# Top-k attention masks: GpSimd's compare without its multiply, seven masks of ten instead of eight, and shift rows ahead of a group's last mask

**Profiler page.** One profiled execution on the slowest core, in us unless ns is written; L12 is line 12 of the kernel. 1 busy time (PEld: TensorE's weight loads), 2 busy tenths in 40 slices (PEclk: granted clock), 3 DMA queues, 4 the chain that ended last, 5 costly groups with the idle time before them and its releaser, 6 DMA issues. The chain is left out here.

```text
span 40310.6 us, 614016 instructions
## 1 busy us (share of the span) xinstructions
PE 27108.1 (67%) x190808; PEld 12212.7 (30%) x190809; DVE 28327.6 (70%) x143544; ACT 22973.2 (57%) x28833; POOL 29043.0 (72%) x8112
## 2 busy tenths in 40 slices
PE   4547676666767667767357677777766777674399
PEld 4533232222323223333123233333332333231122
DVE  5657777777777777777667777777777777775611
ACT  1126676666767667766147576676665677663111
POOL 0019898887989889989049799999887899893000
PEclk7778888888888888888578888888888888886555
DMA  0010000000000000000110000000000000001100
GB/s 36 8 51 5 5 5 4 4 4 4 5 5 5 5 4 5 5 5 5 51 49 5 4 5 5 5 5 5 5 4 4 5 5 5 4 5 42 54 10 6
DMA packets 133118, 454.22 MB, mean 11 GB/s; under 512 B 29244, under 2 KB 85444, under 8 KB 111240
## 3 DMA queue, kind: packets, MB, share of 16 engines
q1 hardware_dynamic: 129256, 410.72, 3.0%
HBM read 244.71 MB, written 165.93 MB: 10 GB/s over the span
## 5 line engine op out<-in xcount | busy, mean ns | idle before, releaser
L227 POOL TENSOR_SCALAR Z<-S,M 128x3136 uint8<-128x3136 f32 (+1 forms) x2560 | 27776.2, 10858 | 3040.0 <-PE banks L331 1566.8
L505 DVE MAX8 C<-S 128x8 f32<-128x112 f32 x89600 | 18926.4, 267 | 5649.5 <-ACT S L416 4731.4
L416 ACT COPY S<-banks 128x896 f32<-128x896 f32 (+1 forms) x12800 | 10267.6, 821 | 4207.1 <-DVE C L505 2113.7
L446 ACT ACTIVATE W<-banks 128x1024 f32<-128x1024 f32 (+1 forms) x9524 | 9792.7, 1029 | 2418.9 <-PE banks L331 2356.6
L284 PE MATMUL banks<-K,Q 96*128 96x448 bf16 x22400 | 6636.9, 374 | 3350.3 <-ACT S L416 1904.3
L322 PE MATMUL banks<-Q,K 99*128 99x512 bf16 (+2 forms) x22550 | 6575.4, 377 | 2202.5 <-ACT S L416 1652.1
L367 PE MATMUL banks<-W,V 128*32 128x512 f32 (+1 forms) x45100 | 7008.6, 599 | 109.0 <-ACT W L449 79.0
L331 PE MATMUL banks<-NEG,Z 128*128 128x128 bf16 (+3 forms) x64350 | 6388.8, 225 | 0.0
L331 PEld LDWEIGHTS banks<-NEG,Z 128*128 128x128 fp8e4 (+1 forms) x64350 | 5183.4, 102 | 2143.1 <-issue 423.2
L322 PEld LDWEIGHTS banks<-Q,K 99*128 99x128 bf16 (+1 forms) x22550 | 1709.8, 101 | 7054.7 <-ACT S L416 3699.2
L331 PE MATMUL banks<-NEG,ZA 128*128 128x128 bf16 (+1 forms) x16100 | 3636.4, 226 | 0.0
(11 more groups left out here) (204 smaller groups left out, 22330.1 us busy)
## 6 DMA issues: line engine op xcount, KB each, us to landing
q<-ln_o SPq DMA_DIRECT2D x20, 1568.0 KB, 5.1
ln_x<-y SPq DMA_DIRECT2D x16, 1568.0 KB, 6.0
K<-k_parts SPq DMA_DIRECT2D x130, 147.0 KB
Q<-q_parts SPq DMA_DIRECT2D x130, 147.0 KB
q_parts<-pj_parts SPq DMA_DIRECT2D x24, 784.0 KB, 4.7
k_parts<-pj_parts SPq DMA_DIRECT2D x24, 784.0 KB, 7.8
V<-v_rows SPq DMA_DIRECT2D x130, 112.5 KB, 7.4
v_rows<-pj_vt SPq DMA_DIRECT2D x8, 1800.0 KB, 11.8
```

What stands on the lines that cost most here:

```text
L227: pool.tensor_scalar(mask_at(tile)[0:rows, :].bitcast(U8), m.S[0:rows, slot(tile), :], m.M8[0:rows, side(i), t, 31:32], ONE, ALU.is_lt, AL ...
L416: act.copy(m.S[0:rows, slot(tile), at:at + CW * w].rearrange("p (a n) -> p a n", a=w), m.AB[0:rows, pair(score_at[a]):pair(score_at[a]) + ...
L446: ins = act.activation(m.W[:, e % 4, 0:n_banks, :], m.AB[:, b:b + n_banks, :], ACT.Exp)
L505: ins = dve.max(m.C[0:rows, tile % 2, TOP_AT + k:RANKED:CHUNKS], m.S[0:rows, slot(tile), CHUNK * k:CHUNK * k + CHUNK])
```

**Old kernel.**

- time, median of 3 runs: 40,325.48 us (40,321.85 to 40,326.12)
- profiled execution: time, span: 40,312.3 us, 40,310.6 us
- granted TensorE clock, mean: 0.802
- TensorE busy: 27,108.1 us (67%)
- VectorE busy: 28,327.6 us (70%)
- ScalarE busy: 22,973.2 us (57%)
- GpSimd busy: 29,043.0 us (72%)

**Task.**

```python
q, kk, v = (proj(wq), proj(wk), proj(wv))
scores = jnp.einsum('bhqd,bhkd->bhqk', q, kk) * scale
vals, idx = jax.lax.top_k(scores, k)          # k = 32
w = jax.nn.softmax(vals, axis=-1)
vg = jnp.take_along_axis(v[:, :, None, :, :], idx[..., None], axis=3)
out = jnp.einsum('bhqk,bhqkd->bhqd', w, vg)
```

**Modification.** The constant 56.0 (the byte 0x38) is gone: GpSimd writes the compare's result as the integer 1, and that byte, read as fp8, is 2^-9. NEG is larger by 2^9. Of ten tiles GpSimd masks seven and ScalarE three. In GpSimd's list the shift rows of a group come ahead of the mask of its last tile. The sizes of Z and ZA follow MAKERS: seven masks of fp8 and three of bf16.

```diff
-MAKERS = "PPAPPPPAPP"
+MAKERS = "PAPPAPPPAP"
...
-ONE = 56.0
...
                 pool.tensor_scalar(mask_at(tile)[0:rows, :].bitcast(U8), m.S[0:rows, slot(tile), :],
-                                   m.M8[0:rows, side(i), t, 31:32], ONE, ALU.is_lt, ALU.mult).then_inc(z_pool, 1)
+                                   m.M8[0:rows, side(i), t, 31:32], None, ALU.is_lt).then_inc(z_pool, 1)
...
                 for t in range(NT):
+                    if t % 4 == 3 or t == NT - 1:
+                        shift_parts(i, t // 4)
                     if maker(NT * i + t) == "P":
                         mask(NT * i + t)
-                    if t % 4 == 3 or t == NT - 1:
-                        shift_parts(i, t // 4)
...
-                dve.tensor_scalar(m.NEG[:, :], m.ident[:, :], -2.0 ** 60, None, ALU.mult)
+                dve.tensor_scalar(m.NEG[:, :], m.ident[:, :], -2.0 ** 69, None, ALU.mult)
```

**Outcome.** New time over old: 0.888, so faster.

The changed kernel takes 35,822.6 us (median of 4 runs, 35,795.2 to 35,845.8) against 40,325.4 us before: a ratio of 0.888, 95% interval 0.887 to 0.890, so 11.2% faster.

What follows compares the result with a forecast made beforehand. GpSimd's masks were taken to bound the attention layers: at the old price 25,900 us plus 3,040 idle and some hundreds, 37,200 in all; with a cheaper compare 35,900. It took 36,700 between them, 8 in 10 for 35,700 to 37,700.

Steps and rivals of the forecast that it cites:

- GpSimd sets the pace: Both attention layers, some 32,400 us, run at GpSimd's pace; 2,560 masks at 10.86 us fill 27,776 us.
- VectorE's 1,370 us ahead of searches: VectorE stood 1,370 us ahead of searches for masks still being made; the prediction said these waits shrink too.
- At the old price of a mask, 37,200 us: If the single compare is no cheaper, GpSimd still paces the attention layers: 29,300 us for them, 37,200 in all.
- With a cheaper compare, 35,900 us: If masks get cheaper, VectorE and ScalarE limit the attention layers: 7.75 us a tile, 28,000 us, about 35,900 in all.
- allowance for ScalarE's extra masks: In the attention layers, ScalarE's extra masks were taken to raise the time per tile from 7.45 to 7.75 us.
- The weight of the two cases: Whole kernel: 36,700 us, taken between 37,200 at the old mask price and 35,900 with a cheaper compare.
- 320 x 10.86 = 3,470 us less on the engine that paces the layers: Attention layers: moving a tenth of all masks, 320, off GpSimd saves it 3,470 us at 10.86 us each.
- an engine with room: ScalarE, about a fifth idle in a stretch without a search, takes 320 masks at 2.92 us, 935 us more.
- I count little for it: Shift rows ahead of a group's last mask spare TensorE and ScalarE waits, but behind the same GpSimd queue; little gain.
- up to 14 us: Size of the TensorE and ScalarE waits that putting shift rows ahead of a group's last mask would spare.
- Slower, if a single compare takes over 12.4 us: Above about 12.4 us, GpSimd's 2,240 masks would eat the 3,470 us; at 12.7 us about 41,000; slower 0.03.
- TensorE's larger exponent costs nothing: TensorE's multiplication of masks with the larger NEG was claimed to add no time.

**Why the prediction was right on the direction and the range, and which of its steps missed.**

The main cause of the gain is the single compare. A mask of 3,136 scores takes GpSimd 8.21 us with one operation and 10.86 with two, and before the change GpSimd's masks set the pace of both attention layers. With the compare changed alone, masks and order as before, the kernel took 35,363.9 us, 12.3% less than before and 1.3% less than the whole change. Beside it the other two parts brought nothing; moving a mask of ten to ScalarE lost time. The cheaper compare and the moved mask relieve the same queue, so their worth doesn't add up: with the dearer compare the moved mask would have been a gain, as told below.

**GpSimd sets the pace: right.** The prediction read this from a stretch in which GpSimd was busy 196.75 of 200 us and the other engines about 80%. Shown by the runs: with 2.65 us off each mask, and nothing else changed, the kernel was 4,941 us faster, and when a multiply was put back behind the compare in the changed kernel, it lost 1,222 us again. VectorE's three waits (for copies of scores, ahead of searches, for the check's flags) fell by 4,435 us of the 4,517 that the span lost from before to after the change, and its busy time by 85. The prediction read VectorE's 1,370 us ahead of searches as waiting for masks, though the profile names masks for 345 of them only; with the single compare they fell to 421, which bears the reading out.

**At the old price of a mask, 37,200 us: right.** It was GpSimd's work for seven masks of ten, 25,900 us, plus idle time. That case was run: in the changed kernel with a multiply by 1.0 behind the compare a mask took 10.86 us, the idle time ahead of masks was 3,289 us, and the kernel took 37,044.6 us.

**With a cheaper compare, 35,900 us: right, and this is the case that came, though two misses in it partly cancel.** It took 7.75 us for a tile, from eight tiles that passed in 59.6 us just after a search, plus an allowance for ScalarE's extra masks. With the attention layers shorter by the 4,517 us of the span, and 2,740 us of searches and 438 us of waits ahead of them taken off, 24,700 us are left for 3,200 tiles: 7.72 us each. The same sum for the kernel with the compare changed alone, which has two masks of ten on ScalarE, gives 7.57 us. So the eight tiles, at 7.45, were 0.12 us too quick a base, and the third mask cost 0.15 us a tile where 0.30 was allowed. That the total met within 0.03 us is in part luck.

**The weight of the two cases: the step that missed.** No row priced the single compare, and the prediction set 36,700 us between the two, 877 us above the measured time, which lies only 123 us inside its range. The missing term was that price, 8.21 us. The only saving that the prediction priced was the moved mask, and at the price that came this is the part that loses; the direction would have held at either price.

**"320 x 10.86 = 3,470 us less on the engine that paces the layers": right only at the old price.** With two operations, and the shift rows ahead in both kernels, seven masks of ten in place of eight took the time from 40,422.5 to 37,044.6 us, 3,378 us. With one operation the same move took it from 35,450.2 to 35,822.6 us, a loss of 372. The prediction called ScalarE "an engine with room"; by the share of busy time it was. But its list is in order: during a mask of 2.9 us it copies no scores, and VectorE waits for those (1,811.5 us after the change, against 438 ahead of searches and 131 for flags). Its wait for the copies was 1,128.9 us with two masks of ten on ScalarE, 1,811.5 with three and 2,290.9 with four, and the times followed: 35,450, 35,823 and 36,313 us. Of that wait some 390, 870 and 1,270 us fell during such a mask or in the 3 us after one. The runs show that ScalarE's share costs this, and that the third mask also gave something back: 343 us less of waits ahead of searches and for flags. How far the place of each mask in the ten matters was not tried.

**The order of the shift rows: "I count little for it": right.** Alone it made the kernel 117 us slower, although TensorE's wait for the shift rows fell from 4,198 to 1,964 us. The wait moved to the masks of the same queue: TensorE then waited 904 us for masks ahead of its fills, where it had waited for none, ScalarE's wait for filled scores rose by 1,377 us and VectorE's ahead of searches by 468. The prediction called these waits "up to 14 us"; the longest of them was 30.7 us, which changed nothing. In the changed kernel, putting the shift rows back behind the mask left the ratio to the kernel before at 0.888, and with the single compare and eight masks of ten the new order cost 86 us, measured across two chips. Why it costs a little where GpSimd makes eight of ten is only argued: the six small operations now push back the group's last mask, for which fills and searches wait.

**Slower, if a single compare takes over 12.4 us:** it took 8.21.

**TensorE's larger exponent costs nothing:** right as far as shown. It was never run alone, but a masking multiplication took 225 ns before and 224 after.

**What to carry to other kernels.**

When one engine's in-order queue paces a stage, as GpSimd's did here, cut the price of its instruction before moving work off it, and then ask again whether the work should be moved: the move that gave 3,378 us at the old price lost 372 at the new one. A large wait on a slow engine is no gain to be had by reordering its queue, if the same queue is met again a few instructions later: here 2,234 us of such waiting went and the kernel was 117 us slower. The next limit could be read in the kernel before, from the tiles that passed just after a search, when GpSimd was ahead: 7.45 us each there, and 7.57 once its masks were cheap.

**What the runs showed of the hardware.**

A GpSimd compare of 128x3136 fp32 scores with a per-partition threshold, written as bytes, took 8.21 us, 2.62 ns for each of the 3,136 columns; a second operation in the same instruction brought it to 10.86 us, 3.46 ns, whether its constant was 56.0 or 1.0. The half-filled tiles of 64 rows took as long (8,221 ns). That the time doesn't hang on the constant is shown; other operations and types were not tried. VectorE's compare in the searches, without a second operation and written as fp8, does the same number of scores in this, in the changed kernel:

```profile
L579 DVE TENSOR_SCALAR Z<-S,M 128x3136 fp8e4<-128x3136 f32 x69 | 127.9, 1853 | 5.4
```

GpSimd thus took 4.4 times as long as VectorE. The Trainium skill, page "GPSIMD Engine Reference", section 4.1 "Engine selection", says of elementwise add, mul and max on a tile that GpSimd is about twice as slow for two inputs and that "1-input is roughly line-rate". For this compare, with one tile as its input and a threshold for each partition in SBUF, the traces disagree, with 8.21 us against 1.85, and the measurement decides.

TensorE's granted clock, which the traces record at two levels, 1.2 and 2.4 GHz, had a mean of 0.91 of the higher one in a stretch of 200 us before, where TensorE was busy 80%, and of 0.96 in a stretch after, where it was busy 91%. Over the whole execution the mean was 0.802 before and 0.838 after. It doesn't simply follow busy time: with the order alone changed TensorE was busy 27,826 us, against 27,108 before, at a mean of 0.794.
